# Channel sums in four partition quarters with 32 columns of ones, and the spatial map spread by DMA, in a two-layer convolution kernel on one core

**Profile.** The page is one execution under the profiler, slowest core; times in us unless marked ns, Lnnn a source line. Parts: engine busy times, 40 slices in busy tenths (PEclk is TensorE's granted clock), DMA queues, the critical chain, the costliest instruction groups (busy, mean ns, idle before and its releaser), DMA issues.

```text
span 13253.2 us, 225759 instructions
## 1 busy us (share of the span) xinstructions
PE 11160.4 (84%) x72518; PEld 9166.9 (69%) x72518; DVE 10476.7 (79%) x23249; ACT 5229.4 (39%) x10057; POOL 7956.7 (60%) x7204
## 2 busy tenths in 40 slices
PE   4899888889888898988888898898888889889840
PEld 1677677777767777776777777677777767777730
DVE  6688888888888888888888888888888878887542
ACT  2434443434444343444444344434434443443212
POOL 0166666667666666666666666666666666667750
PEclk7788777878778777877878787777888777788755
DMA  0154444445444444444444444444454444444569
GB/s 19 41 154 135 137 136 121 143 137 153 132 137 136 127 142 140 143 140 136 134 132 141 144 142 135 138 128 134 140 151 141 135 138 129 136 138 149 161 182 288
DMA packets 625532, 1830.83 MB, mean 138 GB/s; under 512 B 134439, under 2 KB 244527, under 8 KB 608950
## 3 DMA queue, kind: packets, MB, share of 16 engines
q0 software_dynamic: 460800, 1416.04, 36.6%
q1 hardware_dynamic: 163516, 399.67, 9.6%
HBM read 1534.82 MB, written 280.37 MB: 137 GB/s over the span
## 4 chain that ended last, share of the span: by engine, by line
PE 56%; DVE 20%; issue 9%; ACT 6%; DMA 6%; POOL 3%; SPq 0%; DVEq 0%; ACTq 0%; POOLq 0%
PE bank L753 13%; PE bank L773 9%; DVE sums L1106 8%; PE bank L599 6%; PE bank L588 5%; PE bank L765 4%; DVE gbuf L1238 4%; PE bank L689 3%; PE bank L629 3%; POOL gbuf L555 3%; PE bank L663 3%; DMA xb<-x_scratch 2%; DMA corner_scratch<-cort 2%; PE bank L648 2%; DMA gbuf<-corner_scratch,rowi 2%
## 5 line engine op out<-in xcount | busy, mean ns | idle before, releaser
L555 POOL DMA_INDIRECT gbuf<-corner_scratch,rowi x7200 | 7956.5, 1105 | 4876.8 <-PE bank L765 2307.0
L1238 DVE SCALAR_TENSOR_TENSOR gbuf<-gbuf,wts 128x192 f32<-128x192 f32 (+1 forms) x14400 | 4417.7, 361 | 493.3 <-DMA gbuf<-corner_scratch,rowi 459.5
L1106 DVE SCALAR_TENSOR_TENSOR sums<-hbuf,wdw,sums 128x784 f32<-128x784 f32 x3072 | 3174.0, 1033 | 66.2 <-issue 34.4
L753 PE MATMUL bank<-wc,aux 102*128 102x164 f32 x14400 | 2188.5, 308 | 11.5 <-DMA aux<-freq_scratch 11.5
L753 PEld LDWEIGHTS bank<-wc,aux 102*128 102x128 f32 x14400 | 2105.0, 195 | 100.1 <-DMA aux<-freq_scratch 15.9
L773 PE MATMUL bank<-wd,samp 97*128 97x96 f32 x14400 | 2135.8, 314 | 19.9 <-ACT zc L996 19.8
L773 PEld LDWEIGHTS bank<-wd,samp 97*128 97x128 f32 x14400 | 2083.0, 231 | 39.8 <-ACT samp L985 32.5
L985 ACT ACTIVATE samp<-bank 96x384 f32<-96x384 f32 x2400 | 1162.5, 484 | 1894.1 <-PE bank L765 1881.9
L588 PE MATMUL bank<-xb,w1t 96*128 96x392 f32 (+1 forms) x2240 | 1399.1, 717 | 433.4 <-ACT hbuf L836 403.2
L765 PE MATMUL bank<-ident,gbuf 128*96 128x128 f32 x7200 | 1422.2, 313 | 168.8 <-ACT samp L985 106.2
L836 ACT ACTIVATE hbuf<-bank,scb 128x392 f32<-128x392 f32 (+1 forms) x1024 | 706.8, 690 | 1464.7 <-PE bank L588 994.0
(11 more groups left out here) (155 smaller groups left out, 12037.1 us busy)
## 6 DMA issues: line engine op xcount, KB each, us to landing
corner_scratch<-cort SPq DMA_DIRECT2D x416, 384.0 KB
gbuf<-corner_scratch,rowi POOLq DMA_INDIRECT x7200
gbuf<-z_scratch SPq DMA_DIRECT2D x32, 1200.0 KB, 12.9
xb<-in_x SPq DMA_DIRECT2D x32, 1176.0 KB
x_scratch<-xb SPq DMA_DIRECT2D x32, 1176.0 KB, 6.3
xb<-x_scratch SPq DMA_DIRECT2D x32, 1176.0 KB, 16.8
out<-dwo SPq DMA_DIRECT2D x32, 1176.0 KB, 8.4
z_scratch<-zc SPq DMA_DIRECT2D x192, 192.0 KB, 3.1
```

What stands on the lines that cost most here:

```text
L555: pool.indirect_dma_start(out=gbuf[:, k, 4 * a:4 * a + 4, :].rearrange("p a c -> p (a c)"), out_offset=None, in_=corner_d[sa.par], in_offs ...
L753: mm = pe.matmul(bank[:, a * CO:(a + 1) * CO], aux[:, q:q + P], wc[:, tap, :], start=(tap == 0), stop=(tap == TAPS - 1))
L1106: dve.scalar_tensor_tensor(out=ends if tap == TAPS1 - 1 else acc, in0=hb[:, top:top + QUART, dx:dx + W], scalar=wdw[:, k, tap + 1:tap + 2] ...
L1238: ins = dve.scalar_tensor_tensor(out=to, in0=step, scalar=wts[:, sa.par, t, THIRD * th + a, axis:axis + 1], in1=to, op0=ALU.mult, op1=ALU.add)
```

**Old kernel.**

| | before |
|---|---|
| time, median of 3 (lowest to highest) | 13227.06 us (13216.12 to 13255.0) |
| profiled execution, its time / its span | 13255.07 us / 13253.2 us |
| PE busy / PEld busy | 84% / 69% |
| DVE / ACT / POOL busy | 79% / 39% / 60% |
| mean granted TensorE clock | 0.783 of full speed |
| chain that ended last, by engine | PE 56%, DVE 20%, issue 9%, ACT 6%, DMA 6%, POOL 3% |
| one image: end of the sigmoid of the spatial map (ACT) / start of the first scaling (DVE) | 4217.2 us / 4226.1 us |

**Task.**

```python
mag  = jnp.abs(jnp.fft.rfft2(x, norm='ortho'))
fe   = mag.mean(1, keepdims=True)                        # sum over 96 channels
...
mean = x.mean(1, keepdims=True)                          # sum over 96 channels
l2   = jnp.sqrt((x * x).mean(1, keepdims=True) + 1e-06)  # sum over 96 channels
fe_up = jax.image.resize(fe, (b, 1, h, w), method='bilinear')
s  = jnp.concatenate([mean, l2, fe_up], 1)
s  = _conv(s, sdh_w, sdh_b, (7, 0), groups=3)            # 15 taps along h
s  = _conv(s, sdw_w, sdw_b, (0, 7), groups=3)            # 15 taps along w
sa = jax.nn.sigmoid(_conv(jax.nn.relu(_conv(s, sr1_w, sr1_b, (1, 1), groups=3)), sr2_w, sr2_b))
y  = x * ca * sa                                         # ca: one value per channel, sa: one 56x56 map
magy   = jnp.abs(jnp.fft.rfft2(y, norm='ortho')).mean(1, keepdims=True)   # sum over 96 channels
freq_e = jax.image.resize(magy, (b, 1, h, w), method='bilinear')
...
# deformable 3x3 convolution of y, gated; batch norm; relu(zn + x)
```

**Patch.** The sums over channels become products with a weight matrix of 32 columns of ones: four of them fill one bank, each with its own quarter of the image (or of the frequencies) and its own 32 partitions of the result. ScalarE copies a bank to SBUF, and four DMAs bring one partition of each quarter to its place in the small maps. The maps now lie with h on the partitions, so the convolution along h comes before that along w. Means move from ticks 0 to 3 to ticks 11 and 12, and some ticks around them shift; the squares go to the padded image buffer. The spatial map is stored in DRAM and loaded into 96 partitions of SBUF by one broadcast DMA, in place of the 56 products, and VectorE scales from SBUF.

```diff
-N_MEANS = 4
+N_MEANS = 2
...
-    put("means", N_MEANS, 0)
+    put("means", N_MEANS, 11)
     put("sums", N_MEANS, 12)
-    for tick, name in ((11, "squares"), (12, "root0"), (15, "energy0"), (16, "pooled"), (16, "resize"), (17, "along_w"), (18, "along_h"),
+    for tick, name in ((10, "squares"), (12, "root0"), (13, "energy0"), (14, "pooled"), (16, "resize"), (17, "along_h"), (18, "along_w"),
...
+                            if name in ("means", "sums"):
+
+                                wait(sp, s_fev, at.at(N_F, F_USE[name, j] + 1))
+                                sp.sem_inc(s_sturn, 1)
+                                for q in range(4):
+                                    r = HALF * j + CH * q
+                                    sp.dma_start(smap[r:r + CH, 0 if name == "means" else 1, :],
+                                                 flat[name][32 * q:32 * q + 1, CH * W * j:CH * W * (j + 1)]).then_inc(s_map, 16)
+                            if name in ("energy0", "energy1"):
+
+                                wait(sp, s_fev, at.at(N_F, F_USE[name, 0] + 1))
+                                sp.sem_inc(s_sturn, 1)
+                                for q in range(4):
+                                    k, skip = min(8 * q + 8, KW), max(8 * q + 8 - KW, 0)
+                                    sp.dma_start(fek[8 * q:k, :], flat[name][32 * q:32 * q + 1, skip * H:8 * H]).then_inc(s_fek, 16)
+                            if name == "spatial":
+
+                                wait(sp, s_sa, at.at(1, 1))
+                                sp.sem_inc(s_sturn, 1)
+                                wait(sp, s_sab, at.at(32, 0))
+                                sp.dma_start(sa_d[:, :], samap[:, :]).then_inc(s_sab, 16)
+                                wait(sp, s_sab, at.at(32, 16))
+                                sp.dma_start(abuf[0:C, 0:PIX].rearrange("c (h w) -> c h w", w=W),
+                                             sa_d[None, :, :].broadcast_to([C, H, W])).then_inc(s_sab, 16)
...
-            def freq_sum(at, b, f):
-                wait(pe, s_root, at.at(2, f + 1))
-                for k in range(KW):
-
-                    mm = pe.matmul(b[0:KW, 0:H], pick[:, KW - 1 - k:2 * KW - 1 - k], magv[:, k, :],
-                                   start=(k == 0), stop=(k == KW - 1))
+            def channel_sums(bank, parts):
+
+                for q, src in enumerate(parts):
+                    n = 1
+                    for size in src.shape[1:]:
+                        n *= size
+                    mm = pe.matmul(bank[32 * q:32 * q + 32, 0:n], ones[0:C, 0:32], src, start=True, stop=True)
                 return mm
...
-                    for a in range(QUART):
-                        h = QUART * j + a
-                        src = xb[:, at.par, h * W:(h + 1) * W] if name == "means" else abuf[0:C, h * W:(h + 1) * W]
-                        mm = pe.matmul(b[0:W, a:a + 1], src, ones[0:C, 0:1], start=True, stop=True)
+                    rows = [HALF * j + CH * q for q in range(4)]
+                    channel_sums(b, [xb[:, at.par, r * W:(r + CH) * W] if name == "means" else auxg[0:C, r + 1:r + CH + 1, 1:57]
+                                     for r in rows]).then_inc(s_fmm, 1)
+                elif name in ("energy0", "energy1"):
+                    b = f_bank(at, F_USE[name, 0])
+                    wait(pe, s_root, at.at(2, int(name[-1]) + 1))
+                    channel_sums(b, [magv[:, k:k + 8, :] for k in (0, 8, 16, KW - 8)]).then_inc(s_fmm, 1)
+                elif name in ("resize", "resize1"):
+                    b = small(at, name)
+                    wait(pe, s_fek, at.at(128, 128 if name == "resize1" else 64))
...
-                elif name == "scale":
-
-                    if j == 0:
-                        wait(pe, s_fev, at.at(N_F, BEFORE_SCALE))
-                        wait(pe, s_sa, at.at(1, 1))
-                    wait(pe, s_y, at.at(7, j - 1) if j > 1 else 0)
-                    b = f_banks[j % 2]
-                    for a in range(8):
-                        h = 8 * j + a
-                        mm = pe.matmul(b[0:C, a * W:(a + 1) * W], ident[0:H, h:h + 1].broadcast_to([H, C]),
-                                       samap[:, :], start=True, stop=True)
-                    mm.then_inc(s_bc, 1)
...
                 elif name == "scale":
-                    wait(dve, s_bc, at.at(7, j + 1))
                     if j == 0:
+                        wait(dve, s_sab, at.at(32, 32))
                         wait(dve, s_fev, at.at(N_F, F_USE["excite", 0] + 1))
...
-                                             in1=f_banks[j % 2][0:C, 0:8 * W].rearrange("p (r w) -> p r w", w=W),
+                                             in1=abuf[0:C, 8 * j * W:8 * (j + 1) * W].rearrange("p (r w) -> p r w", w=W),
```

More of the change, by code:

```diff
@@ L55 @@
 N_CV = -(-NT // 3)
-N_MEANS = 4
+N_MEANS = 2
 FFT_USES = 2 * 7 + 2 * 8
-SMALL = ("means", "sums", "energy0", "resize", "along_w", "along_h", "squeeze", "conv3", "excite", "energy1", "resize1")
+SMALL = ("means", "sums", "energy0", "resize", "along_h", "along_w", "squeeze", "conv3", "excite", "energy1", "resize1")
 N_F = 2 * FFT_USES + GT + N_CV + 2 * N_MEANS + len(SMALL) - 2
@@ L238 @@
 assert len(F_USE) == N_F
-BEFORE_SCALE = F_USE["rows1", "turn", 0]
-assert all(name == "scale" or not uses(name, j) for st, name, j in ATTEND if 22 <= st < 28)
 def build(nc, d, out):
@@ L246, in build @@
     z_d = nc.dram_tensor("z_scratch", [N, C, FLAT], F32, kind="Internal").ap()
+    sa_d = nc.dram_tensor("sa_scratch", [H, W], F32, kind="Internal").ap()
     freq_d = nc.dram_tensor("freq_scratch", [H, W], F32, kind="Internal").ap()
@@ L282, in build @@
         gatem = sb("gatem", [P, NT])
-        smap = sb("smap", [W, 3, H])
+        smap = sb("smap", [H, 3, W])
         umap = smap
@@ L314, in build @@
         ones = sb("ones", [P, H])
-        pick = sb("pick", [C, 2 * KW - 1])
         epsb = sb("epsb", [P, 2])
@@ L344, in build @@
         spec = abuf[0:C, :].rearrange("p (k h) -> p k h", h=H)
+        flat = {"means": abuf[:, 0:2 * CH * W], "sums": abuf[:, 2 * CH * W:4 * CH * W],
+                "energy0": abuf[:, 4 * CH * W:4 * CH * W + 8 * H], "energy1": abuf[:, FQ1 * H - 8 * H:FQ1 * H]}
         hid = mag[:, 0:NT * GATC].rearrange("p (t c) -> p t c", c=GATC)
@@ L370, in build @@
         s_zeroed = sem("s_zeroed")
-        s_pick = sem("s_pick")
         s_coord = sem("s_coord")
@@ L393, in build @@
         s_sa = sem("s_sa")
-        s_bc = sem("s_bc")
+        s_sab = sem("s_sab")
+        s_map = sem("s_map")
+        s_fek = sem("s_fek")
         s_y = sem("s_y")
@@ L681, in attend @@
                     b = f_bank(at, F_USE[name, j])
-                    if j == 0 and name == "means":
-                        wait(pe, s_x1, at.at(8, 8))
-                    if j == 0 and name == "sums":
+                    if j == 0:
                         wait(pe, s_xsq, at.at(1, 1))
-                    for a in range(QUART):
-                        h = QUART * j + a
-                        src = xb[:, at.par, h * W:(h + 1) * W] if name == "means" else abuf[0:C, h * W:(h + 1) * W]
-                        mm = pe.matmul(b[0:W, a:a + 1], src, ones[0:C, 0:1], start=True, stop=True)
-                    mm.then_inc(s_fmm, 1)
[L691 to L695, removed]
+                    rows = [HALF * j + CH * q for q in range(4)]
[8 more added lines that the diff above has]
+                    wait(pe, s_fek, at.at(128, 128 if name == "resize1" else 64))
+                    pe.sem_inc(s_eturn, 1)
+                    pe.matmul(b[0:H, 0:W], fek[:, :], resz[:, :], start=True, stop=True).then_inc(s_fmm, 1)
+                elif name == "along_h":
+                    b = small(at, name)
+                    wait(pe, s_map, at.at(256, 256))
+                    pe.sem_inc(s_eturn, 1)
+                    for c in range(3):
+                        mm = pe.matmul(b[0:W, c * H:(c + 1) * H], smap[:, c, :], bandh[:, c, :], start=True, stop=True)
+                    mm.then_inc(s_fmm, 1)
                 elif name == "along_w":
@@ L698, in attend @@
                     for c in range(3):
[L699 to L704, removed]
+                        pe.matmul(b[0:H, c * W:(c + 1) * W], umap[:, c, :], bandw[:, c, :], start=True, stop=False)
                         mm = pe.matmul(b[0:H, c * W:(c + 1) * W], ones[0:1, 0:H], brow[:, c, :], start=False, stop=True)
@@ L723, in attend @@
                     pe.matmul(b[0:C, 0:1], cp2t[:, :], z24[:, :], start=True, stop=True).then_inc(s_fmm, 1)
-                elif name == "scale":
-                    if j == 0:
-                        wait(pe, s_fev, at.at(N_F, BEFORE_SCALE))
-                        wait(pe, s_sa, at.at(1, 1))
-                    wait(pe, s_y, at.at(7, j - 1) if j > 1 else 0)
-                    b = f_banks[j % 2]
-                    for a in range(8):
-                        h = 8 * j + a
```

(31 more changed lines are left out.)

**Predicted.** TensorE was taken as the bound, with 56% of the span: 14 to 16 us per image of path saved, less 3 and 2 us for hops, net 9 to 11, about 330 us over 32 images; 12,900 us, between 12,550 and 13,220.

**Effect.** Faster: a run takes 3.4% less time than it did.

The changed kernel took 12780.14 us (median of 4 runs, 12766.31 to 12787.79) against 13228.99 us of the kernel before, with one more run than above: a ratio of 0.9657, 95% interval 0.964 to 0.9675, or 449 us less, 14.0 us per image. The forecast was 12,900 us.

What follows compares the result with a forecast made beforehand.

Steps and rivals of the forecast that it cites:

- The spread of the spatial map: Between sigmoid and last scaling: 10.9 us per image of TensorE products count as path; the DRAM way is charged 3 us.
- The price of the new sums: Channel sums on TensorE: 24 products per image cost 21 us if the quarters follow one another, less if they overlap.
- The small DMAs: Between the second energy sum and its resize: a small transfer now stands there, charged 2 us per image.
- Not all of it is path: TensorE does 20 to 26 us less per image, of which 14 to 16 us are taken as path.
- the new hops: Spatial map's way through DRAM, charged 3 us, and the small transfer before the second resize, 2 us, per image.
- The strongest way to a slower end: Spread DMA beside the gathers holds up VectorE, small hops eat the sums' saving: extra 5 us per image, 13,390 us; slower 0.12.

**Why the prediction was right, and which term was off.**

The main cause of the measured 449 us is work taken off TensorE in two stages whose gains add: with the spread by DMA alone the kernel took 204 us less (13031.3 us against 13235.3), with the new channel sums alone 266 us less (12969.3 us). Most of the sums' part is the four quarters' running at once: with the same products one after the other the whole change was 212 us slower. The forecast had the direction, the cause and the range, 12,550 to 13,220 us; its likeliest value, 12,900 us, was 120 us too high, because it priced the new sums too high; that it expected 1.5 us per image too much of the spread hid a part of this.

**The spread of the spatial map: right.** The forecast counted the 10.9 us per image of products as path, since VectorE had room there (17 of 35 us busy), and charged 3 us for the way through DRAM, net 7.9 us. Alone, this part measured 204/32 = 6.4 us. The way from the start of the sigmoid to the first scaling grew from 9.2 to 11.2 us in the image shown, within the estimate of 10 to 13, and the stretch of the scaling fell from 32.2 to 22.9 us.

**The price of the new sums: the mis-sized term.** The forecast priced the 24 products per image one after another at 21 us, allowed for an overlap that would make it 15, and left 3 to 5 us per image as the sums' path gain, 1 to 3 after 2 us for their DMAs. The sums measured 9.1 us of TensorE per image (290 us in all) and a gain of 266/32 = 8.3 us. The price was about right for products in turn: with all four quarters in the same columns of the array, and as many products, copies and DMAs, the sums took 753 us, 23.5 us per image, and the kernel 12992.3 us, 212 us more. Taken from the sums' 266 us, which were measured with the old spread, that leaves 54 us, 1.7 us per image, as the forecast had it. What it missed is the overlap in full. In four partition quarters, eight instructions took 1.54 us where two of one ordinary product took 1.57 us.

**The small DMAs: the charge stands open, and a second wait cost nothing that shows.** The forecast took 2 us per image off for the small DMA between the second frequency sum and its resize. TensorE waits there 104 us in all, 3.3 us per image, and the chain that ended last runs through this DMA in the seven images looked at; no run took it away, so its price is open. The forecast did not name the same step ahead of the first resize, where TensorE waits 137 us, 4.3 us per image. With one DMA for a group instead of four that wait fell to 2 us (the second's to 63 us, 2.0 us per image), and the kernel took 12768.7 us, the same within the intervals of some 40 us. What TensorE no longer waited for the DMA it waited for VectorE: its idle time ahead of the product that takes the mixed samples rose from 201 to 344 us.

**Not all of it is path: right.** TensorE lost 1,319 us of products and got 290 us, 1,028 us less, and the span fell by 483 us between the two profiled executions. TensorE's idle time grew by 296 us (span less busy time: 2,093 to 2,389 us), and its other products took about 250 us longer (its busy time fell by 779 us only, 11,160 to 10,381). With the new hops charged, the forecast kept 9 to 11 of 20 to 26 us per image; measured, 14.0 of 32 us were kept, about the same share. The forecast named VectorE as the limit while the first means ran; after the change that is so from the transform's rows to the squares, 46.4 of 46.9 us busy, and, nearly, up to the sigmoid.

**The strongest way to a slower end** was that the spread would hold up VectorE and the small hops would eat the sums' gain. VectorE did wait for the spread, but 64 us in all, 2.0 us per image, and the sums kept 8.3 us per image with their small hops in place.

**What to carry to other kernels.**

Small-output products of one stage can be laid so that each writes its own 32 partitions of a bank; price them then as nearly one product, not as four (here 1.54 against 5.38 us), and check in the timeline that the group lasts as long as one. When a new wait shows up on an engine, ask which engine is busy throughout the same stretch before calling it a cost: here 134 us of waiting ahead of one product went away and came back as waiting for VectorE, which was busy for 94% of that stretch, and the time stayed. Parts of a change that act in different stages are best timed alone; here they added up, 204 and 266 us against 449.

**What the runs showed of the hardware.**

Small transfers from one partition to seven held the issuing queue for 0.70 us each (median of 512), 11 us for the sixteen of an image; one that takes four partitions to 28, with the bytes of four, held it for 0.54 us (median of 128). In these two runs the number of issues, not the bytes, made the queue.

Some of TensorE's products that the change does not touch became slower. The most by far were the sampling taps, 14,400 instructions in both kernels, with 2135.8 us before and 2256.9 after:

```profile
L786 PE MATMUL bank<-wd,samp 97*128 97x96 f32 x14400 | 2256.9, 326 | 19.8 <-ACT zc L1012 19.8
```

From the squares to the sigmoid the mean granted clock, as a share of 2.4 GHz, was 0.64 before and 0.60 after, and 0.71 with the quarters in turn; over the run 0.783, 0.776 and 0.801. While the packed sums ran it stayed at 0.50 (1.2 GHz, 4022.4 to 4036.0 us), and while the same products ran in turn it rose to 1.00 (2.4 GHz, 4078.8 to 4092.0 us). These two kernels differ in little but the packing, so the lower clock comes with it; by what way, and what it costs in time, was not tried.
